# First loads in another order, a later wait for the constants, and twenty matmuls on zeros at the start of a fused attention and mixture-of-experts kernel

## The chip, the cores and the metric

The kernel runs on one core of a Trainium2 chip. The metric is device time in microseconds (us), the median of several executions. One execution was also taken by the hardware profiler; all rows below are from it.

Names used here: TensorE (PE, with PEld for its weight loads), VectorE (DVE), ScalarE (ACT), GpSimd (POOL), SyncE (SP, which here issues nearly all direct DMAs).

## The reference

Input are 4 x 1024 tokens of width 256. One layer of causal bucketed linear attention is followed by a layer norm, then a mixture of 8 experts (top 2) with a shared expert, then a second layer norm:

```python
qkv = x @ W_qkv.T                                # 16 heads of 16
q = softmax(q, -1) * 16 ** -0.5 ; k = exp(k)     # buckets of 64 tokens
context = cumsum over buckets of k^T v           # only earlier buckets are seen
attn = (q @ context) / max(q @ cumsum(k), 1e-6)
x = layernorm(x + attn @ W_out.T)
routing = softmax(x @ router_w.T + router_b) ; top 2, renormalised
y = gelu(x @ w1s.T + b1s) @ w2s.T + b2s          # shared expert
y = y + sum over the 2 chosen experts e of weight_e * ffn_e(x)
out = layernorm(x + y)
```

## The kernel before

The work has two large parts. Part A (to about 205 us of the span) handles attention, first layer norm and router logits, one step for each of 32 tiles of 128 tokens, pipelined over five steps of lag. Part B is the feed-forward work: tiles of 256 tokens through the shared expert and through slots that are gathered by expert. The change touches only the start of part A.

Precision is kept by splitting a float32 operand into a bfloat16 high part and a bfloat16 rest; a product is three bfloat16 matmuls. So, before the first projection, the query, key and value weights (`wqkv_f`, 128 x 2 x 768 in float32) have to be split: ACT or DVE writes the high part (`wqkv[0]`), DVE the rest (`wqkv[1]`). The token rows, transposed (`xT`), are split in the same way, the high part by ACT (L736), the rest by POOL (L1191).

The order of the work on each engine is the order in which the code is written; engines wait for each other through semaphores. There is one queue for SP's DMAs. At the start it holds, in this order: all of `wqkv_f` (768 KB, semaphore `s_wq`), the first rows `xT[0]` (256 KB), the constants `const` (452 KB: identity, mask, thresholds; `s_const`), a bias, the output weights, router weights, `b1`, and the first piece of the expert weights `stage[0]` (576 KB). In its step 0 SP then issues two more loads, waits until DVE has cleared the tile `zero` (`s_init` at 3, L365), stores zeros, and issues the load of `stage[1]` (L374).

DVE clears some tiles (L923 to L925), writes the high part and the rest of the query weights (L928, L930, the first increment of `s_init`), waits for ACT's high part of the key and value weights (L790) and writes their rest (L932, the second increment). It waits for the constants, makes four small tiles and two copies of them (L937, L939), clears `zero` (L940, the third increment), and enters its steps.

PE waits for `s_const` (L625) and the first increment of `s_init`, then runs steps. In step 0 it computes only the query projection into the bank `Q` (6 matmuls of 256 columns) and, after the second increment of `s_init` (L599), the key and value projection into the bank `KV` (6 matmuls of 512 columns), both at L559. Step 1 begins with `context` (L550), which needs ACT's three readings of `KV` (L778, L779, L780) and DVE's mask tile (L854); then it turns the query tile against the identity in the constants (L579), and projects the next tile. In its steps ACT also takes the query's exponential (L760) after DVE's maximum and subtraction (L875, L878), and converts the piece of expert weights in `stage` (L786), for which it waits until that is loaded. POOL's first split is followed by waits for the constants and a bias.

Of the kernel before, what the change touches and what calls it, by code (L numbers as in the profile page):

```python
# [26 lines left out]
P = 128  # L27
# [6 lines left out]
TOP = 2  # L34
# [53 lines left out]
def build(nc, xT_d, x_d, wqkv_d, wout_d, ffn_d, b1_d, b2_d, rw_d, const_d, out_d):  # L88
    with ExitStack() as ctx:
        def sb(name, shape, dt):  # L90
            return ctx.enter_context(nc.sbuf_tensor(name, shape, dt))
# [33 lines left out]

        region = sb("region", [P, REGION], F32)
# [75 lines left out]

        s_const, s_wq, s_w0, ld_b2s = sem("s_const"), sem("s_wq"), sem("s_w0"), sem("ld_b2s")
# [129 lines left out]
        def _(sp):  # L333
            sp.dma_start(wqkv_f, wqkv_d).then_inc(s_wq, 16)
            sp.dma_start(xT[0], xT_d[:, :, 0:TILE]).then_inc(ld_xT[0], 16)
            sp.dma_start(const[:], const_d).then_inc(s_const, 16)
# [202 lines left out]
        def _(pe):  # L539
# [33 lines left out]
            def step(t, k):  # L573
                if live(t, 1):
                    context(t - 1, (k - 1) % BT, 0)
                    wait(pe, s_expq, t)
                    wait(pe, s_qTe, t - 1)
                    for g in range(KC):
                        mm = pe.transpose(EQT[:, g * P:(g + 1) * P], eq[(k - 1) % 2][:, g * P:(g + 1) * P], ident)  # L579
                    mm.then_inc(s_eqT, 1)  # L580
# [44 lines left out]
            pe.wait_ge(s_const, 16)  # L625
# [105 lines left out]
        def _(act):  # L731
# [57 lines left out]
            act.wait_ge(s_wq, 16)  # L789
# [60 lines left out]
        def _(dve):  # L850
# [13 lines left out]

            def step(t, k):
# [7 lines left out]
                if live(t, 0):  # L873
                    wait(dve, s_q, t + 1)
                    dve.tensor_reduce(qmax, heads(Q[:, 0:D]), X, ALU.max).then_inc(s_qmax, 1)  # L875
                    wait(dve, s_qmax, t + 1)
                    wait(dve, s_expq, t)
                    dve.tensor_tensor(heads(qs), heads(Q[:, 0:D]), qmax.unsqueeze(2).to_broadcast([P, HEADS, HD]),  # L878
                                      ALU.subtract).then_inc(s_qsub, 1)
                if live(t, 5):  # L880
# [40 lines left out]

            for j in range(2):
# [11 lines left out]
            dve.wait_ge(s_const, 16)  # L934
            for j in range(2):
                for g in range(KC):
                    dve.tensor_scalar(mc[j][:, g, CW:NW], mask[:, P:CW], GUARD, None, ALU.mult)  # L937
            for k in range(TOP):
                dve.tensor_copy(pair[:, k, :, 0], const[:, C_TOK:C_TOK + TILES])  # L939
            dve.memset(zero[:], 0.0).then_inc(s_init, 1)  # L940
# [394 lines left out]
```

## Time and profile before

| | us |
|---|---|
| median of 3 runs | 791.03 (788.95 to 791.35) |
| the profiled execution, its own time | 791.41 |
| its span, first to last instruction | 789.5 |
| PE busy | 754.0 (96% of the span) |
| ACT busy | 465.4 (59%) |
| POOL busy | 398.4 (50%) |
| DVE busy | 372.1 (47%) |

The own time is 1.9 us above the span. The page's row of slices (40 equal ones) reads 4 for PE in the first slice and 9 in nearly all others: PE idles at the start, and seldom later. The columns of each view are told at its first group below.
### The profile page before, as it was taken

To read this page: it belongs to the slowest core of one execution; us is meant where nothing else is said; L and a number is where in the kernel's file an instruction comes from. 1 tells how busy PE (TensorE), PEld (TensorE's weight loads), DVE (VectorE), ACT (ScalarE), POOL (GpSimd) and SP (SyncE) were. 2 spreads that over 40 slices of the span, in tenths; PEclk is the share of its full clock that TensorE was granted. 3 is DMA by queue.
4 is the path that set the end of the run, shared out by engine and by line. 5 is a ranking of instruction groups with operands and counts; after the bars stand their busy time and mean duration, and the time that the engine had idled before them with its cause. 6 is when DMAs were issued, how large, how long until landed. Compare 5 with 4: busy or idle time off the path is not lost.

```text
span 789.5 us, 22426 instructions
## 1 busy us (share of the span) xinstructions
PE 754.0 (96%) x6508; PEld 625.3 (79%) x6509; DVE 372.1 (47%) x1025; ACT 465.4 (59%) x1045; POOL 398.4 (50%) x457
## 2 busy tenths in 40 slices
PE   4999999999799999999999999999999999999985
PEld 2777777777578888888888888888888888778875
DVE  3667666666574333334343333334333333333574
ACT  4787887877435555555555555555555545655664
POOL 2788888887238787023343433343333333223364
PEclk9999999999699999999999999999999999999998
DMA  7777777786349998334444334444333334333843
GB/s 228 222 260 239 258 228 249 236 256 199 121 120 281 251 276 227 75 49 67 67 67 59 55 59 60 67 67 67 59 57 60 59 59 68 46 52 62 234 124 117
DMA packets 135037, 106.71 MB, mean 135 GB/s; under 512 B 71376, under 2 KB 124368, under 8 KB 134992
## 3 DMA queue, kind: packets, MB, share of 16 engines
q1 hardware_dynamic: 121696, 88.37, 41.3%
q0 software_dynamic: 13296, 17.77, 13.7%
q8 instruction: 25, 0.41, 0.2%
q14 instruction: 20, 0.16, 0.1%
HBM read 49.73 MB, written 42.87 MB: 117 GB/s over the span
## 4 chain that ended last, share of the span: by engine, by line
PE 85%; DVE 7%; issue 3%; POOL 2%; ACT 2%; DMA 1%; SPq 0%; DVEq 0%; POOLq 0%; ACTq 0%
PE bank L650 28%; PE bank L669 27%; PE bank L559 8%; PE bank L550 5%; PE bank L697 4%; PE bank L683 3%; PE bank L619 3%; PE bank L609 3%; DVE region L1083 2%; PE bank L590 1%; DVE region L1127 1%; PE bank L570 1%; ACT region L803 1%; PE bank L579 1%; DMA const<-in_const 1%
## 5 line engine op out<-in xcount | busy, mean ns | idle before, releaser
L816 ACT ACTIVATE region<-bank,b 128x256 f32<-128x256 f32 (+1 forms) x448 | 202.8, 453 | 251.3 <-PE bank L650 186.8
L669 PE MATMUL bank<-weights,region 128*128 (+1 forms) x2256 | 257.6, 273 | 4.4 <-DVE region L1083 4.3
L650 PE MATMUL bank<-region,weights 128*128 128x256 bf16 x2256 | 259.2, 276 | 1.5 <-issue 0.4
L1083 DVE TENSOR_TENSOR region<-region 128x512 bf16<-128x512 f32 (+1 forms) x224 | 146.1, 652 | 230.3 <-ACT region L803 230.3
L650 PEld LDWEIGHTS bank<-region,weights 128*128 (+1 forms) x2256 | 219.7, 99 | 35.5 <-issue 5.1
L669 PEld LDWEIGHTS bank<-weights,region 128*128 128x128 bf16 x2256 | 218.0, 98 | 35.0 <-DVE region L1083 7.2
L1265 POOL DMA_INDIRECT residual_rows<-region,row_slot x71 | 113.9, 1604 | 145.1 <-DVE region L1115 128.7
L803 ACT ACTIVATE region<-region 128x512 bf16<-128x512 f32 (+1 forms) x224 | 131.7, 588 | 5.5 <-PE bank L669 3.7
L1250 POOL TENSOR_SCALAR row_slot<-mark,const 128x1 int32<-128x1 f32 x71 | 24.5, 350 | 125.5 <-DMA residual_rows<-region,row_slot 83.7
L559 PE MATMUL bank<-region 128*128 128x512 bf16 (+1 forms) x384 | 70.3, 335 | 8.3 <-DMA const<-in_const 8.3
L1196 POOL TENSOR_TENSOR weights<-region,weights 128x1152 f32 (+1 forms) x32 | 75.9, 2373 | 0.0
L1236 POOL DMA_INDIRECT slot_rows_split<-region,slot_i x64 | 66.3, 1036 | 18.1 <-issue 14.9
L559 PEld LDWEIGHTS bank<-region 128*128 128x128 bf16 x384 | 38.7, 106 | 26.8 <-DMA const<-in_const 8.0
L1111 DVE TENSOR_TENSOR region<-bank,region 128x256 f32<-128x256 f32 x71 | 27.1, 419 | 69.5 <-PE bank L669 68.8
L550 PE MATMUL bank<-region 128*128 128x136 f32 x256 | 46.2, 303 | 2.0 <-ACT region L780 1.4
L550 PEld LDWEIGHTS bank<-region 128*128 128x128 f32 x256 | 34.4, 191 | 16.4 <-issue 8.6
L697 PE MATMUL bank<-weights,region 128*128 x216 | 37.0, 283 | 4.2 <-issue 3.3
L683 PE MATMUL bank<-region,weights 128*128 128x128 bf16 x432 | 39.4, 223 | 0.9 <-ACT region L816 0.9
L683 PEld LDWEIGHTS bank<-region,weights 128*128 x432 | 31.9, 99 | 6.9 <-issue 1.5
L786 ACT ACTIVATE weights<-region 128x1152 f32 (+1 forms) x32 | 37.3, 1164 | 0.2 <-DMA region<-in_ffn 0.2
L760 ACT ACTIVATE region<-region 128x256 f32<-128x256 f32 x32 | 13.3, 417 | 36.5 <-DVE region L878 36.5
L619 PE MATMUL bank<-region 128*128 128x256 f32 x128 | 33.0, 380 | 0.6 <-ACT region L754 0.6
(127 smaller groups left out, 656.2 us busy)
## 6 DMA issues: line engine op xcount, KB each, us to landing
region<-in_ffn SPq DMA_DIRECT2D x32, 576.0 KB, 4.1
slot_rows_split<-zero SPq DMA_DIRECT2D x31, 286.5 KB, 3.9
region<-token_rows_split SPq DMA_DIRECT2D x16, 512.0 KB, 7.1
region<-residual_rows SPq DMA_DIRECT2D x27, 256.0 KB, 5.7
region<-in_b SPq DMA_DIRECT2D x40, 128.0 KB, 3.2
region<-in_xT SPq DMA_DIRECT2D x16, 256.0 KB, 4.2
region<-in_x SPq DMA_DIRECT2D x32, 128.0 KB, 4.0
token_rows_split<-region SPq DMA_DIRECT2D x32, 128.0 KB, 3.7
```

What stands on the lines that cost most here:

```text
L550: mm = pe.matmul(ctx_ps[:, g, :], ek[k % 2][r][:, g * P:(g + 1) * P], vx[k % 2][:, g, :], start=(k == 0 and r == 0 and g == 0), stop=(k == ...
L559: mm = pe.matmul(out, xs[k % 2][:, xp * KC + c, :], wqkv[wp][:, c, lo:hi], start=(n == 0 and c == 0), stop=(n == len(terms) - 1 and c == K ...
L650: mm = pe.matmul(H[f % 4][:, 0:TILE], weights(part * ALL_W + c * FF + f * P, P), XT[p][:, xpart * KC + c, :], start=(m == 0 and c == 0), s ...
L669: mm = pe.matmul(Y[h][:, 0:D], src[:, f, h * P:(h + 1) * P], w2, start=(f == 0 and part == 0 and src is hh), stop=(f == FC - 1 and src is hl))
L683: mm = pe.matmul(H[f % 4][:, 0:P], W[:, bass.ds(base + (part * ALL_W + c * FF + f * P), P)], XS[q % 4][:, xpart * KC + c, :], start=(m == ...
L697: mm = pe.matmul(Y[n % 2][:, 0:D], src[:, f, columns(n)], W[:, bass.ds(base + (part * ALL_W + KC * FF + f * D), D)], start=(f == 0 and par ...
L803: act.activation(hh[:, 2 * g:2 * g + 2, columns(n)], hf[g % 2][:, :, columns(n)], ACT.Copy)\
L816: act.activation(hf[f // 2 % 2][:, f % 2, columns(n)], H[f % 4][:, 0:width], ACT.Gelu_apprx_tanh, bias=bias).then_inc(s_g, 1)
L1083: dve.tensor_tensor(hl[:, 2 * g:2 * g + 2, columns(n)], hf[g % 2][:, :, columns(n)], hh[:, 2 * g:2 * g + 2, columns(n)], ALU.subtract).the ...
L1196: pool.tensor_tensor(w_part(t, 1), stage[k % 2], w_part(t, 0), ALU.subtract).then_inc(s_wl, 1)
L1236: pool.indirect_dma_start(slot_d, bass.IndirectOffsetOnAxis(ap=slot_i[:, c, k:k + 1], axis=0), sc_f[q][:, t, :], None).then_inc(st_sc[q], 16)
L1265: pool.indirect_dma_start(res_d, bass.IndirectOffsetOnAxis(ap=idx_s[p][:, h:h + 1], axis=0), yo[p][:, h, :], None, compute_op=ALU.add).the ...
```

## The change

SP's first loads become three: `xT[0]`, then columns 0 to 255 of `wqkv_f` (the query weights, 256 KB, `s_wq`), then the other 512 columns (key and value weights, 512 KB, with a semaphore of their own, `s_wkv`, for which ACT's L790 now waits). The rest of the queue follows as before. PE no longer waits for the constants ahead of its steps, but in step 1, ahead of the first matmul that reads the identity. DVE's work on the constants, with the wait for them and with the clearing of `zero`, moves from ahead of the steps into step 0, behind the query's maximum and subtraction. A new tile `idle` is cleared by DVE's first instruction, and PE, ahead of its steps, runs 20 matmuls of 256 columns on it; their result is written to a bank and never read.

```diff
         @block.sync
         def _(sp):
-            sp.dma_start(wqkv_f, wqkv_d).then_inc(s_wq, 16)
             sp.dma_start(xT[0], xT_d[:, :, 0:TILE]).then_inc(ld_xT[0], 16)
+            sp.dma_start(wqkv_f[:, :, 0:D], wqkv_d[:, :, 0:D]).then_inc(s_wq, 16)
+            sp.dma_start(wqkv_f[:, :, D:3 * D], wqkv_d[:, :, D:3 * D]).then_inc(s_wkv, 16)
             sp.dma_start(const[:], const_d).then_inc(s_const, 16)
...
                     context(t - 1, (k - 1) % BT, 0)
                     wait(pe, s_expq, t)
                     wait(pe, s_qTe, t - 1)
+                    if isinstance(t, int) and t == 1:
+                        pe.wait_ge(s_const, 16)
...
-            pe.wait_ge(s_const, 16)
+            pe.wait_ge(s_idle, 1)
+            for _ in range(20):
+                pe.matmul(X2B[:, 0:D], idle[:, 0:P], idle[:], start=True, stop=True)
             pe.wait_ge(s_init, 1)
             steps_A(pe, step)
...
             split_x(0, 0)
-            act.wait_ge(s_wq, 16)
+            act.wait_ge(s_wkv, 16)
             act.activation(wqkv[0][:, :, D:3 * D], wqkv_f[:, :, D:3 * D], ACT.Copy).then_inc(s_wqh, 1)
...
+            def constants():
+
+                dve.wait_ge(s_const, 16)
+                for j in range(2):
+                    for g in range(KC):
+                        dve.tensor_scalar(mc[j][:, g, CW:NW], mask[:, P:CW], GUARD, None, ALU.mult)
+                for k in range(TOP):
+                    dve.tensor_copy(pair[:, k, :, 0], const[:, C_TOK:C_TOK + TILES])
+                dve.memset(zero[:], 0.0).then_inc(s_init, 1)
...
                     dve.tensor_tensor(heads(qs), heads(Q[:, 0:D]), qmax.unsqueeze(2).to_broadcast([P, HEADS, HD]),
                                       ALU.subtract).then_inc(s_qsub, 1)
+                if isinstance(t, int) and t == 0:
+                    constants()
...
+            dve.memset(idle[:], 0.0).then_inc(s_idle, 1)
             for j in range(2):
                 dve.memset(vx[j][:, :, P:CW], 1.0)
```

On PE the start of the program reads as follows in the kernel before. A row is a line of code, the operation, what it writes and reads, its shape, how often, and the semaphores it waits for; L559 is the projection, L550 the context, L579 the turning of the query tile.

```order
L559 MATMUL bank<-region 128x256 [waits s_xl,s_init,s_const]
L559 MATMUL bank<-region 128x256 x5
L559 MATMUL bank<-region 128x512 [waits s_init]
L559 MATMUL bank<-region 128x512 x5
L550 MATMUL bank<-region 128x136 [waits s_vc,s_expk,s_mask]
L550 MATMUL bank<-region 128x136
L579 MATMUL bank<-const,region 128x128 [waits s_expq]
```

And in the changed kernel, where the numbers of the lines have moved: L632 is the matmul on zeros, L562 the projection, L553 the context, L584 the turning.

```order
L632 MATMUL bank<-idle 128x256 [waits s_idle]
L632 MATMUL bank<-idle 128x256 x19
L562 MATMUL bank<-region 128x256 [waits s_xl,s_init]
L562 MATMUL bank<-region 128x256 x5
L562 MATMUL bank<-region 128x512 [waits s_init]
L562 MATMUL bank<-region 128x512 x5
L553 MATMUL bank<-region 128x136 [waits s_vc,s_expk,s_mask]
L553 MATMUL bank<-region 128x136
L584 MATMUL bank<-const,region 128x128 [waits s_const,s_expq]
```

The wait for the constants has moved from the first projection to the first turning; the two waits on `s_init`, one ahead of each projection, stand where they stood.

On DVE, from the split of the query weights to the first reading of a context, before:

```order
L928 CAST region<-region 128x2x256 [waits s_wq]
L930 TENSOR_TENSOR region<-region 128x2x256 [waits s_r]
L932 TENSOR_TENSOR region<-region 128x2x512 [waits s_wqh]
L937 TENSOR_SCALAR region<-const 128x8 [waits s_const]
L937 TENSOR_SCALAR region<-const 128x8 x3
L939 COPY pair<-const 128x32 x2
L940 MEMSET zero 128x573
L875 TENSOR_REDUCE region<-bank 128x16 [waits s_q]
L878 TENSOR_TENSOR region<-bank,region 128x256 [waits s_qmax]
L854 MEMSET region 128x2x136
L856 TENSOR_TENSOR region<-bank,const 128x2x136 [waits s_ctx]
```

In the changed kernel, where L948, L950 and L952 are the three parts of the weights' split, L892 and L895 the query's maximum and subtraction, and L861 the clearing of the mask tile:

```order
L948 CAST region<-region 128x2x256 [waits s_wq]
L950 TENSOR_TENSOR region<-region 128x2x256 [waits s_r]
L952 TENSOR_TENSOR region<-region 128x2x512 [waits s_wqh]
L892 TENSOR_REDUCE region<-bank 128x16 [waits s_q]
L895 TENSOR_TENSOR region<-bank,region 128x256 [waits s_qmax]
L877 TENSOR_SCALAR region<-const 128x8 [waits s_const]
L877 TENSOR_SCALAR region<-const 128x8 x3
L879 COPY pair<-const 128x32 x2
L880 MEMSET zero 128x573
L861 MEMSET region 128x2x136
L863 TENSOR_TENSOR region<-bank,const 128x2x136 [waits s_ctx]
```

The seven instructions on the constants and on `zero` have moved behind the query's two; the rest of the key and value weights still stands ahead of both.

## Rows read from the trace of the kernel before

**Rows 1.** Chain of waits, start of the span: start us, us, what.
```profile
1.90 6.34 DMA const<-in_const
...
8.28 4.04 PE bank L559 x12
...
12.34 0.38 ACT region L778
...
13.67 1.25 PE bank L550 x4
14.92 0.43 PE bank L579 x2
15.34 2.79 PE bank L559 x12
18.13 0.65 PE bank L609 x8
...
21.14 1.95 PE bank L559 x12
```
**Rows 2.** Waits from 40 to 92 us: us in total, times, longest.
```profile
ACT weights L786 <- DMA region<-in_ffn: 0.2, 1, 0.2
```
**Rows 3.** Timeline to 20 us: start, us, engine, line, tiles, count [idle before <-releaser].
```profile
0.79 0.07 DVE L923 MEMSET region<- 128x16 f32 x1 [0.79 <-PEq L1329]
...
5.23 0.43 DVE L928 CAST region<-region 128x512 bf16<-128x512 f32 x1 [2.89 <-DMA region<-in_wqkvT]
5.69 0.69 DVE L930 TENSOR_TENSOR region<-region 128x512 bf16<-128x512 f32 x1
6.38 0.42 ACT L736 ACTIVATE region<-region 128x256 bf16<-128x256 f32 x1 [4.39 <-DMA region<-in_xT]
6.70 1.04 ACT L790 ACTIVATE region<-region 128x1024 bf16<-128x1024 f32 x1
6.88 0.67 POOL L1191 TENSOR_TENSOR region<-region 128x256 bf16<-128x256 f32 x1 [6.46 <-ACT region L736]
7.78 1.23 DVE L932 TENSOR_TENSOR region<-region 128x1024 bf16<-128x1024 f32 x1 [1.40 <-ACT region L790]
...
9.53 0.54 DVE L940 MEMSET zero<- 128x573 f32 x1
9.98 0.36 DVE L875 TENSOR_REDUCE region<-bank 128x16 f32<-128x256 f32 x1
...
10.81 0.28 DVE L854 MEMSET region<- 128x272 f32 x1
...
19.25 1.16 ACT L786 ACTIVATE weights<-region 128x1152 bf16<-128x1152 f32 x1
```
**Rows 4.** DMA issues at 4.55, 10.09 and 11.05 us: size, us to landing.
```profile
region<-in_ffn SPq DMA_DIRECT2D x1, 576.0 KB, 7.5
...
residual_rows<-zero SPq DMA_DIRECT2D x1, 256.0 KB, 3.2
...
region<-in_ffn SPq DMA_DIRECT2D x1, 576.0 KB, 5.7
```
**Rows 5.** Window view, first loads: busy by engine, granted clock, DMA share, GB/s.
```profile
5.00:6.00 1.00, 0.00 (x0) 0.00 (x0) 0.74 (x2) 0.00 (x0) 0.00 (x0) 1.00 0.37 96
```
**Rows 6.** Groups by form, 8 to 13 us: busy us, mean ns.
```profile
L559 PE MATMUL bank<-region 128*128 128x512 bf16 x6 | 2.8, 634 | 0.0
```
**Rows 7.** Groups by form, 21 to 23.5 us.
```profile
L559 PE MATMUL bank<-region 128*128 128x512 bf16 x6 | 1.5, 379 | 0.0
```
**Rows 8.** PE's timeline around 211 us.
```profile
205.64 6.28 PE L650 MATMUL bank<-region,weights 128*128 128x256 bf16 x30 [0.26 <-DVE logits L884]
213.79 0.70 PE L657 MATMUL bank<-region,const 128*128 128x256 f32 x2 [1.87 <-DVE region L986]
```
**Rows 9.** Window view of the same stretch; the first busy number is PE's.
```profile
210.00:212.00 2.00, 1.92 (x11) 1.16 (x9) 1.83 (x6) 1.16 (x3) 0.00 (x0) 0.63 1.02 350
...
214.00:216.00 2.00, 2.00 (x11) 1.48 (x11) 1.12 (x4) 0.75 (x2) 0.00 (x0) 0.72 0.00 0
```

More of the change, by code:

```diff
@@ L123, in build @@
         mask = const[:, C_MASK:C_MASK + CW]
+        idle = sb("idle", [P, D], HALF)
         region = sb("region", [P, REGION], F32)
@@ L201, in build @@
         PRE, TOT = bank[4], bank[5]
+        s_idle, s_wkv = sem("s_idle"), sem("s_wkv")
         s_const, s_wq, s_w0, ld_b2s = sem("s_const"), sem("s_wq"), sem("s_w0"), sem("ld_b2s")
@@ L933, in _ @@
                 .then_inc(s_init, 1)
[L934 to L940, printed above, removed]
             steps_A(dve, step)
```

## The prediction

> **What bounds the kernel now.** I read the busy table and the slices first: PE is busy 96% of the span, and its only weak slice at this end is the first. The chain of waits says what that slice is made of [rows 1]. The constants land at 8.24 (1.90 + 6.34), PE projects the first tile from 8.28 to 12.32, ACT empties the bank until 13.5, and from 13.67 on PE is on the chain with short breaks. Is all that follows tied to PE? The waits in the steady steps say so [rows 2]: ACT waited for a weight piece once in nine steps, 0.2 us. So PE's work of step 1, at 13.67, is the mark to follow: what it starts earlier or later the whole kernel should end earlier or later, until another resource takes over. DMA queue and POOL are not tight enough there to absorb a few us, except as told below.
>
> The clock is the second bound of this stretch. The key and value projection, 6 matmuls of 512 columns, took 2.8 us at a mean of 634 ns [rows 6], and 1.5 us at 379 ns later [rows 7]: the first is the 1.2 GHz level, the second 2.4 GHz. The projection of step 1, 12 matmuls, took 2.79 us against 1.95 in step 2 [rows 1]. The excess of 0.84 us is what 1.68 us at the low level cost, so the clock rose at 15.34 + 1.68 = 17.0, 3.3 us after PE took up work at 13.67. The 4.04 us of work that ended at 12.32 had not raised it in time to help.
>
> **The loads.** Before, 768 KB of weights landed at 5.2 and the rows, last of 1,024 KB, at 6.38 [rows 3]. The change asks for the same 1,024 KB in another order, so its last part, the key and value weights, takes the place of the rows: I take 6.4. The first 256 KB, the rows, are issued at about 0.7 and need 3.2 us like the 256 KB store on a quiet queue [rows 4]: 3.9. Behind them come the query weights; of the 2.5 us to 6.4 a third is theirs: 4.7 to 4.9. Bounds for the last part: in 5 to 6 us the queue moved only 96 GB/s, at a share of 0.37 [rows 5]; were that pause of some 0.8 us gone, it lands at 5.6. If instead each 256 KB needs the 1.16 us that lay between the weights' and the rows' landing (6.38 - 5.22), three of them after 3.9 make 7.4. The third issue on SP's queue costs it about half a us, and the queue behind it is not delayed by that, since it had loads waiting.
>
> The Trainium skill's "DMA: Bandwidth & Descriptors", section "Anatomy of one DMA", fits a transfer as 2.0 us plus bytes over 436 GB/s; by that, an estimate from the page, the three would all have landed near 5.1, earlier than my lower end. The trace speaks against it as a forecast here: the 768 KB alone landed 4.5 us after its issue, where the fit gives 3.8.
>
> **The query projection.** Rows: 3.9, ACT 0.42 and POOL 0.67 [rows 3], ready by 5.1. Weights: 4.8, then DVE's cast and subtraction, 5.23 to 6.38 before, 1.15: ready at 6.0. So PE starts it at 6.0 to 6.1, 2.2 us sooner than 8.28. That is the visible gain and, I say, not the one that counts.
>
> **The key and value projection.** It needs ACT's 1.04 us (L790) and after it DVE's 1.23 us (L932). Before, ACT began at 6.70 only because it split the rows first, and DVE ended at 9.01 [rows 3]; PE was still in the query projection, which kept it until 12.32 - 2.8 = 9.5. Now ACT begins at 6.45, ends 7.5; DVE 7.55 to 8.8. PE can start at 8.8. So of the wait for constants only 0.7 us was worth having: what is late next is the split of the key and value weights. By the bounds of the load, 8.0 to 9.8: a gain of 1.5, or a loss of 0.3.
>
> **DVE's moved work.** The query's maximum and subtraction were 0.83 us (9.98 to 10.81) and the work on constants 1.06 us (9.01 to 10.07); the mask tile is cleared in 0.28 [rows 3]. In the new order: 8.8 + 0.85 + 1.1 + 0.3 = 11.05, against 11.09 before. PE's context needs it at 13 (below). The cover is 1.9 us, and even a landing of the constants at 9.7 in place of 8.2 would cost nothing, since DVE gets to them at 9.65; at the high clock the cover is 0.6 us. Cost: nothing. `zero` is ready at 10.8 in place of 10.07, which holds SP's two stores and behind them the load of `stage[1]`: issued at 11.8 rather than 11.05, landing 5.7 later [rows 4], 17.5; ACT wants it at 19.25 [rows 3] less the gain of 0.7, so 18.55. It is covered by 1.0 us. Queued behind POOL's wait for constants is its split of the second half of the rows, needed at 13 or so and done before 11. The constants in step 1 have landed four us before PE asks.
>
> **The twenty matmuls.** The clearing of `idle` costs DVE at most 0.27 us like a neighbour of its size class (0.07 for the smallest, 0.54 for `zero`) from 0.79 on, so PE starts at about 1.05. A matmul of 256 columns at the low level takes half of a 512 one: 2.8 us less the last one's tail, 0.2, over six is 0.43, so 0.21; 20 are 4.3 us, ending 5.3, ahead of the projection at 6.0. They delay nothing. Do they raise the clock? PE worked 4.04 us from 8.28 without relief, 3.3 us from 13.67 with it, and from 205.64 on it worked without a break while the level stayed low until, from the 0.63 in 210 to 212, some 11.5 [rows 8, 9] (0.63 is 0.26 of the slice at the high level, 0.52 us before 212). That is 3.3 in one case and 5.8 in the other, so 4.3 us succeed about as often as not. And do they keep it? After them PE idles 0.7 us, projects the query in 0.65 us at the high level or 1.3 at the low one, and idles again from 6.7 or 7.3 to 8.8. In the trace a pause of 1.87 us before 213.79 [rows 8] was enough: 214 to 216 has 0.72 [rows 9], so the level fell again at about 214.9, one us after work resumed, though it had risen only at 211.5. The new pauses are 0.7 and 2.1 us with 0.65 us of work between. I expect the level to be low again for most of the key and value projection whether or not it rose. The gain from the twenty is then nil.
>
> The Trainium skill, "TensorE: Matmul & The Clock Gate", section "What's actually happening", adds that one kernel's count of slow matmuls at its start differs from one execution to the next. No single trace can show that; it would make any such early effect vary in the runs.
>
> **The sum.** Key and value projection starts 0.7 us sooner, its duration and ACT's three readings unchanged (2.8 + 1.35), so context starts at 12.95 in place of 13.67; the clock rises 3.3 us into that stretch as before; all else moves along. 791.41 - 0.7 = 790.7. The own time lies 0.4 above the median of the runs, so the median after may come somewhat lower than this; I leave the forecast at 790.7 for the next reason. The rise of the clock is not fixed: if it took 5.8 us as at 205.64, the additional 2.5 us at the low level cost 1.25 us.
>
> **Rivals.** (1) The twenty raise the clock and it stays up. Then the key and value projection takes 1.5 in place of 2.8 us, context starts at 11.65, and the stretch from 13.67 to 18.13, 4.46 us, shrinks to 0.7 (context at the high level, as half of 1.25 with its tail) + 0.22 + 1.95 = 2.87, 1.6 less. In all 0.7 + 1.3 + 1.6 = 3.6: 787.8. Late next would be the weight pieces: `stage[0]` landed at 12.05 [rows 4], ACT would want it at 11.5; `stage[1]` at 17.5, wanted at 15.65. ACT would stall 0.5 and 1.9 us there, which delays PE only by what exceeds about 1.8 us, next to nothing. For it: 4.3 us of work is more than 3.3. Against it: the fall at 214.9. (2) The loads land sooner, at the lower bound 5.6 or where the page's fit has them: gain 1.5, 789.9. Against it: the landings of the trace. (3) Slower than before: the query projection leaves the long stretch of work that PE had in one piece, 4.04 us before 12.32, and stands alone; work on the key and value part is 2.8 us between two pauses, and the clock rises late in or after step 1's projection. Price 0.5 us for each us by which the rise comes later than 3.3 us after the start of the step. With the 5.8 of rows 8 and 9 it is 1.25 against the gain of 0.7: 791.9. It decides from 1.4 us later on; to be slower by 0.3% it would need 6.8 us later. (4) The key and value weights land at 7.4 since small rows move slowly: 791.7. (5) The change doesn't do what it says, because the twenty end before anything real can use the clock: that is part of the forecast itself.
>
> **How the numbers follow.** Forecast 0.60, rival (1) 0.14, (2) 0.08, (3) 0.12, (4) 0.06. A measurement of this kernel can tell about 0.3%, 2.4 us, from no change: 788.7 to 793.4 around the median. Only (1) lies beyond it. To its 0.14 I add 0.04 for (2) together with a favourable clock: faster 0.18. Slower, by (3) with (4) and something not seen, 0.07. Within: 0.75. The forecast's own range is 789.9 to 791.9, the ends of the load bound and of the clock's rise; taking in rival (1), which is more than a tenth, the range is 787.8 to 792.4, the upper end being (3) and (4) in part together.
>
> **What would show it.** Right: the first 256-column projection near 6.0 and the 512-column ones near 8.8, behind DVE's rest of the weights, at a mean above 600 ns; context near 12.95; step 2's projection 0.7 earlier than 21.14; then the same offset at 60 and at 190 us. Wrong: a mean near 380 ns for the 512-column matmuls (rival 1); ACT's cast of the key and value weights at 5.7 (2) or after 7 (4); slow matmuls still in step 2 (3); or an offset that changes between 60 and 190 us, which would mean that PE is not what ties this part.

## The result, and the profile after

The changed kernel takes 792.81 us, median of 22 runs (790.54 to 793.77); the kernel before, in the same series, 790.83 (788.95 to 791.69, 22 runs). The ratio is 1.0026, with a 95% interval of 1.0018 to 1.0034: slower, by 2.0 us. That is above the forecast of 790.7 and above the end of the range, 792.4.

The profiled execution of the changed kernel took 791.75 us, 0.3 more than that of before (791.41); its span is 789.9 us against 789.5. Both groups of runs spread over some 3 us, and this execution is among the quicker ones of its kernel, while that of before is among the slower ones of its own. So these two traces alone hide most of the difference.

The timeline of the changed kernel, from its start to the end of step 1 (columns as in [rows 3]; L632 is the matmul on zeros, L562 the projection, L743 and L797 ACT's split of the rows and of the key and value weights, L948, L950 and L952 DVE's part, L877 and L880 the work on constants and the clearing of `zero`, L553 the context, L614 the first product that follows step 1's projection):

```profile
1.03 4.45 PE L632 MATMUL bank<-idle 128*128 128x256 bf16 x20 [1.03 <-DVE idle L941]
...
3.89 0.42 ACT L743 ACTIVATE region<-region 128x256 bf16<-128x256 f32 x1 [1.89 <-DMA region<-in_xT]
...
4.56 0.78 DVE L948 CAST region<-region 128x512 bf16<-128x512 f32 x1 [2.08 <-DMA region<-in_wqkvT]
...
6.12 1.05 PE L562 MATMUL bank<-region 128*128 128x256 bf16 x6 [0.64 <-DVE region L950]
...
8.21 1.06 ACT L797 ACTIVATE region<-region 128x1024 bf16<-128x1024 f32 x1 [3.91 <-DMA region<-in_wqkvT]
...
9.30 1.23 DVE L952 TENSOR_TENSOR region<-region 128x1024 bf16<-128x1024 f32 x1 [3.24 <-ACT region L797]
...
10.59 2.74 PE L562 MATMUL bank<-region 128*128 128x512 bf16 x6 [3.42 <-DVE region L952]
...
11.24 0.38 DVE L877 TENSOR_SCALAR region<-const 128x8 f32<-128x8 f32 x4
...
12.39 0.28 DVE L861 MEMSET region<- 128x272 f32 x1
...
14.70 0.70 PE L553 MATMUL bank<-region 128*128 128x136 f32 x4 [1.37 <-ACT region L787]
...
17.50 0.72 PE L614 MATMUL bank<-region 128*64 128x144 f32 x8
```

Read it from the waits in brackets. The twenty matmuls end at 5.48, the query projection starts at 6.12. But ACT waited 3.91 us for the key and value weights, which landed at 8.2; everything behind them slid, and PE sat idle for 3.42 us in front of the key and value projection. It began at 10.59, where before it began at 9.5 [rows 1, 6], and step 1's context at 14.70, where before it was 13.67 [rows 1].

The window view of the same stretch shows the clock (the first busy number is PE's; the number behind POOL's, 1.00 in the first line, is the granted clock):

```profile
8.00:10.00 2.00, 0.00 (x0) 0.00 (x0) 0.70 (x1) 1.36 (x2) 0.18 (x1) 1.00 0.96 305
10.00:12.00 2.00, 1.41 (x4) 0.59 (x5) 1.90 (x10) 0.42 (x1) 1.06 (x1) 0.51 0.81 301
12.00:14.00 2.00, 1.33 (x4) 0.15 (x1) 0.67 (x2) 0.61 (x2) 0.00 (x0) 0.64 0.38 133
14.00:16.00 2.00, 1.30 (x11) 1.27 (x12) 0.44 (x1) 1.93 (x5) 0.00 (x0) 1.00 1.05 300
```

The level had risen behind the twenty: the six matmuls of the query projection took 1.05 us, where they take 1.46 in the traces without the twenty. PE was idle in all of 8 to 10, and the level was 1.2 GHz again for the key and value projection (0.51), the one stretch of work of that size before step 1. In this execution it was up again for step 1, which therefore ran from context to product (the first matmul of L614) in 2.80 us, where the trace of before took 4.39 on its timeline (13.67 to 18.06). That is why this trace is, at that point, 0.6 us ahead of the first trace of before, although it started step 1 a us later.

At the other end of the program, near 740 us, PE waits for DVE (L1096), which waited 3.8 us for rows of the residual to be loaded again:

```profile
741.74 1.49 PE L676 MATMUL bank<-weights,region 128*128 128x256 bf16 x12 [0.59 <-DVE region L1096]
```

In the trace of before PE had no wait at this place. The lead of the start, 0.3 us by then, turned into a lag of 0.3.

### The profile page after: what moved, and what is told of

Same layout as the page of the kernel before. It is cut to its first block and busy times, and to the rows that moved or that the text cites. A ratio compares the mean times of both kernels' runs of the same rounds, so it can differ in the third digit from the quotient of the medians.

```text
span 789.9 us, 22453 instructions
## 1 busy us (share of the span) xinstructions
PE 754.5 (96%) x6512; PEld 627.7 (79%) x6529; DVE 372.9 (47%) x1026; ACT 465.2 (59%) x1045; POOL 400.6 (51%) x457
## 5 line engine op out<-in xcount | busy, mean ns | idle before, releaser
L1096 DVE TENSOR_TENSOR region<-region 128x512 bf16<-128x512 f32 (+1 forms) x224 | 146.2, 653 | 230.2 <-ACT region L810 230.1
L562 PE MATMUL bank<-region 128*128 128x256 bf16 (+1 forms) x368 | 68.2, 328 | 4.8 <-DVE region L952 3.4
L562 PEld LDWEIGHTS bank<-region 128*128 128x128 bf16 x384 | 37.9, 104 | 23.0 <-DVE region L952 3.7
L553 PE MATMUL bank<-region 128*128 128x136 f32 x256 | 45.7, 301 | 2.0 <-ACT region L787 1.4
L553 PEld LDWEIGHTS bank<-region 128*128 128x128 f32 x256 | 33.9, 189 | 16.6 <-issue 8.6
L767 ACT ACTIVATE region<-region 128x256 f32<-128x256 f32 x32 | 13.3, 417 | 35.3 <-DVE region L895 35.3
```

The costliest lines, as they stand in the source:

```text
L553: mm = pe.matmul(ctx_ps[:, g, :], ek[k % 2][r][:, g * P:(g + 1) * P], vx[k % 2][:, g, :], start=(k == 0 and r == 0 and g == 0), stop=(k == ...
L562: mm = pe.matmul(out, xs[k % 2][:, xp * KC + c, :], wqkv[wp][:, c, lo:hi], start=(n == 0 and c == 0), stop=(n == len(terms) - 1 and c == K ...
L1096: dve.tensor_tensor(hl[:, 2 * g:2 * g + 2, columns(n)], hf[g % 2][:, :, columns(n)], hh[:, 2 * g:2 * g + 2, columns(n)], ALU.subtract).the ...
```

## The experiments

Three questions came out of this. Is it the late landing of the key and value weights? Is it the clock? And what is the wait near 740 us? In the tables "product" is the time at which the first matmul of step 1 behind its projection starts (L609 before, L614 here); it measures how late the start of the kernel left PE (18.06 in the first trace of before on its timeline; the chain [rows 1] has 18.13). There are 18 traces, each of a single execution; ratios are to runs of before on the same chip in the same job.

**The twenty alone.** PE, from the kernel before:

```diff
+            pe.wait_ge(s_idle, 1)
+            for _ in range(20):
+                pe.matmul(X2B[:, 0:D], idle[:, 0:P], idle[:], start=True, stop=True)
             pe.wait_ge(s_const, 16)
             pe.wait_ge(s_init, 1)
```

> The kernel before with only the twenty matmuls on zeros (PE still waits for the constants after them; loads and constants in the old order). Theory L (the loss is the late landing of the key and value weights, 8.2 us in the trace of the changed kernel, which moves the start of step 1 from 13.67 to 14.70): nothing of that is here, so the median is that of before within 0.5 us, 790.3 to 791.3, and the projection of the first tile starts near 8.3. Theory C (the loss comes from the clock: the twenty raise it early, at 6.7 us, it falls again, and then has to be earned again later at worse moments): this kernel shows the loss of about 2 us, 792 to 793.

Measured: median 790.58 against 789.53, ratio 1.0012 (1.0001 to 1.0022), between the two theories. The window view of this trace:

```profile
4.00:6.00 2.00, 0.69 (x7) 1.00 0.94 209
6.00:8.00 2.00, 0.00 (x0) 0.79 0.83 283
8.00:10.00 2.00, 1.78 (x8) 0.50 1.04 377
```

Here only PE's own busy time is listed, then the clock. The twenty took 3.65 us in this trace, 4.45 in the one above, so the clock had risen within them; it fell in the pause that followed (0.79, then 0.50), before the first real matmul. So the twenty as such bring nothing: they end too early for the constants that PE still waits for.

**The changed kernel without the twenty.** The rest stays.

```diff
-            pe.wait_ge(s_idle, 1)
-            for _ in range(20):
-                pe.matmul(X2B[:, 0:D], idle[:, 0:P], idle[:], start=True, stop=True)
             pe.wait_ge(s_init, 1)
...
-            dve.memset(idle[:], 0.0).then_inc(s_idle, 1)
```

> The changed kernel without the twenty matmuls and their tile. Theory L: the loss stays, and the clock is low in step 1, so step 1 starts at 14.7 and step 2 at about 22: 1 us later than before; median 792 to 793.5, at or above the changed kernel. Theory C: the loss is gone, median 790 to 791.3.

Measured: median 791.46, ratio 1.0017 (1.0005 to 1.0030), between the ranges of the two theories. Most of the loss stays, so it does not hang on the twenty. In this trace the weights landed at 8.4 and the product started at 17.71; in a second one, below, at 7.9 and 18.84.

**Only the constants later.** From the kernel of the last experiment, the loads put back:

```diff
-            sp.dma_start(xT[0], xT_d[:, :, 0:TILE]).then_inc(ld_xT[0], 16)
-            sp.dma_start(wqkv_f[:, :, 0:D], wqkv_d[:, :, 0:D]).then_inc(s_wq, 16)
-            sp.dma_start(wqkv_f[:, :, D:3 * D], wqkv_d[:, :, D:3 * D]).then_inc(s_wkv, 16)
+            sp.dma_start(wqkv_f, wqkv_d).then_inc(s_wq, 16)
+            sp.dma_start(xT[0], xT_d[:, :, 0:TILE]).then_inc(ld_xT[0], 16)
...
-            act.wait_ge(s_wkv, 16)
+            act.wait_ge(s_wq, 16)
```

> Only the wait for the constants is moved, on PE and on DVE, with DVE's work on them and the clearing of the zero tile; loads in the old order and no twenty matmuls. Theory L: key and value weights land at 5.2 and are split by 9.0 or a little earlier, the rows at 6.4, so PE projects queries from 7.6 and keys and values from 9.0, half a us sooner than before: median 790.0 to 790.8. Rival Z (the later clearing of the zero tile and what SP queues behind it, the stores of zeros and the load of the second weight piece, cost the 2 us): median 792 or more.

Measured: 789.15, ratio 0.9995 (0.9984 to 1.0007), no difference that can be told. PE projects from 7.62, in one piece of 4.10 us to 11.7; the later clearing of `zero` (to 11.05 here) costs nothing visible. The rival that put the loss on SP's stores and the second weight piece falls. This kernel and the one before it differ in the first loads alone and ran in the same job: 789.15 against 791.46, with intervals of the ratio that meet at 1.0005 to 1.0007. Of the parts of the change it is the new loads that cost most.

**Rows first, the weights in one load.**

```diff
             sp.dma_start(xT[0], xT_d[:, :, 0:TILE]).then_inc(ld_xT[0], 16)
-            sp.dma_start(wqkv_f[:, :, 0:D], wqkv_d[:, :, 0:D]).then_inc(s_wq, 16)
-            sp.dma_start(wqkv_f[:, :, D:3 * D], wqkv_d[:, :, D:3 * D]).then_inc(s_wkv, 16)
+            sp.dma_start(wqkv_f, wqkv_d).then_inc(s_wq, 16)
...
-            act.wait_ge(s_wkv, 16)
+            act.wait_ge(s_wq, 16)
```

> The changed kernel, with the weights in one load of 768 KB behind the rows, in place of 256 and 512 KB. Theory L, if the splitting into smaller rows and the third load is what made the slice land at 8.2: it lands at 6.4 to 6.8, step 1 starts near 13.3, median about 1.5 us under the changed kernel, 790.5 to 791.5. If the landing depends on the amount of data ahead and not on the form of the loads, it lands at 8 again and the time is that of the changed kernel, 792.3 to 793.3. Theory C: the time is that of the changed kernel in either case.

Measured: 790.44, ratio 1.0007 (0.9998 to 1.0016), 0.0019 under the changed kernel's, as theory L has it. All 768 KB landed at 6.0:

```profile
6.04 1.06 ACT L796 ACTIVATE region<-region 128x1024 bf16<-128x1024 f32 x1 [1.94 <-DMA region<-in_wqkvT]
```

The same bytes behind the same rows land at 6.0 in one load, and in the split form, in the seven traces that have it without a filled gap, at 6.8, 7.2, 7.7, 7.9, 8.2, 8.4 and 8.5. The split is what is late. Two things differ in it, and no run separates them: the key and value weights are issued as a third load, at 2.10 us in place of 1.46, and they are read in rows shorter than those of the whole. It is not that the bytes ahead fill the time: up to 8.2 us the first trace of the change moved 211 GB/s in the mean, some 1,700 KB, where all three loads are 1,024 KB. Bytes of later loads had passed the last ones of the key and value weights. The Trainium skill, "DMA: Bandwidth & Descriptors", section "Bandwidth", gives for loads issued by GpSimd the rule to batch them to 1 MiB or more. These loads are issued by SP; the traces agree in kind, by 0.8 to 2.5 us at 768 KB.

**The gap filled.** In the changed kernel, 24 more matmuls on zeros between the two projections of step 0.

```diff
                     project(Q[:, 0:D], k, 0, D).then_inc(s_q, 1)
+                    if isinstance(t, int) and t == 0:
+                        for _ in range(24):
+                            pe.matmul(X2B[:, 0:D], idle[:, 0:P], idle[:], start=True, stop=True)
```

> The changed kernel, with 24 more matmuls on zeros between the query projection and the key and value projection of the first tile, where PE idled 3.4 us for the weights that landed at 8.2. Theory C: the clock, once up, stays up, the key and value projection starts near 10.6 at the high level (under 400 ns a matmul), step 1 starts near 13.4 and step 2's projection near 19.2; the slow executions of the changed kernel (792.6 to 793.8) disappear and the median is 2 us or more under it. If the loss is all in the landing of the loads (theory L alone): PE's clock is not what differs, and the median stays within 1 us of the changed kernel, 1 to 2 us above before.

Measured: median 789.50 (788.75 to 790.23), ratio 0.9990 (0.9981 to 0.9999). The loss is gone; the slowest run is under the fastest of the changed kernel. Its PE:

```profile
6.70 2.78 PE L604 MATMUL bank<-idle 128*128 128x256 bf16 x24
...
10.00 1.24 PE L562 MATMUL bank<-region 128*128 128x512 bf16 x5 [0.53 <-DVE region L955]
12.62 0.70 PE L553 MATMUL bank<-region 128*128 128x136 f32 x4 [1.37 <-ACT region L790]
...
15.41 0.72 PE L617 MATMUL bank<-region 128*64 128x144 f32 x8
```

The weights landed at 7.4, within the span of the others, so the loads were not helped. What changed is that the projection ran at the high level (1.24 us for the five recorded of its six matmuls, against 2.74 for six) and step 1 too. The product starts at 15.41. This shows what the high level in that projection is worth, 1.3 us, more than the late weights cost. It does not show that the loss came from the clock, since the first trace of before had the low level there as well.

**One load, and 32 matmuls on zeros.** The one-load kernel with `range(32)`, so that PE has work until its first projection.

> Rows first, then all weights in one load of 768 KB, and 32 matmuls on zeros in place of 20, so that PE works without a break from 1.0 us to the first projection (near 7.3). Theory C (what the start costs is set by where the clock rises, and a pause makes it fall back): the clock rises by about 8 us and stays, the 512-column matmuls take under 400 ns, step 1 starts near 11.1, step 2's projection near 17 to 17.5 in place of 20.97, and all later steps 3 to 4 us sooner; median 3 us or more under before in the same runs. Rival F (something else takes the time back: ACT waits for the weight pieces, or later stages absorb it): step 2 sooner, but the median within 1 us of before.

Measured: median 788.28 (8 runs), ratio 0.9976 (0.9965 to 0.9988), 1.7 us under before, where theory C asked for 3 or more. The product starts at 14.13, and PE is 3.9 us ahead of the first trace of before at step 2 and 3.5 at 187 us. Here the start does what was hoped of the change. A part was given back: near 740 us this trace loses 1.1 us.

**Two kernels again, for second traces.** The changed kernel:

> The changed kernel once more, for a second trace. Theory C: where its time is above 792.5, the trace shows the clock rising early, falling again and staying low through all of step 1, so that step 2's projection starts after 21.5; where it is below 792, as in the first trace, step 2 starts near 20.5.

It took 794.95 us, more than any of the 22 measured runs (at most 793.77), and on another chip. Its window view, and below it PE's timeline:

```profile
8.00:10.00 2.00, 0.81 (x2) 0.28 (x3) 1.97 (x6) 0.22 (x2) 0.00 (x0) 0.50 0.93 265
10.00:12.00 2.00, 1.93 (x5) 0.45 (x3) 1.21 (x7) 0.41 (x2) 0.67 (x1) 0.50 0.92 338
12.00:14.00 2.00, 0.70 (x3) 0.73 (x4) 0.00 (x0) 1.75 (x4) 0.00 (x0) 0.50 1.09 338
14.00:16.00 2.00, 2.00 (x11) 1.60 (x10) 0.44 (x1) 1.20 (x3) 0.23 (x1) 0.50 0.94 282
```

```profile
13.30 1.24 PE L553 MATMUL bank<-region 128*128 128x136 f32 x4 [1.37 <-ACT region L787]
...
18.28 0.72 PE L614 MATMUL bank<-region 128*64 128x144 f32 x8
...
744.43 3.92 PE L676 MATMUL bank<-weights,region 128*128 128x256 bf16 x19 [2.40 <-DVE region L1096]
```

The level is 1.2 GHz from the first of the four windows through all of step 1, which takes 4.98 us from context to product; the weights had landed at 6.8 here. The other loss is at the end: PE waits 2.40 us for DVE, which waited for the reloads. Of the 3.2 us by which it is longer than the first trace of the change, the start explains 0.8 and this wait 1.8 (2.40 against 0.59); 0.65 more follow at once, where the granted clock is 0.70 in 744 to 746 us and 0.50 in 746 to 748.

The kernel before:

> The kernel before once more, for a second trace. Theory C: its fast half (near 789) has a clock that rises within or right after the first projection, so step 2 starts near 19.5; its slow half (near 791) is the first trace, 20.97. Rival T: both halves start step 2 at the same time, and the 1.7 us between them arise at the end of the kernel or at the passage between its two parts.

It took 789.36 us:

```profile
7.95 3.62 PE L559 MATMUL bank<-region 128*128 128x256 bf16 x12 [7.95 <-DMA const<-in_const]
12.94 0.70 PE L550 MATMUL bank<-region 128*128 128x136 f32 x4 [1.37 <-ACT region L780]
...
15.74 0.72 PE L609 MATMUL bank<-region 128*64 128x144 f32 x8
```

The projection of the first tile took 3.62 us in place of 4.04 [rows 1], so the clock rose within it, and step 1 took 2.80 us from context to product in place of 4.39. The two traces, 789.36 and 791.41, part here: PE is 2.3 us ahead of the first at step 2, and ACT and PE 2.1 at the end. So rival T does not hold for this pair. The trace on which the prediction stood was one in which the clock had risen late.

**Does the tile's place matter?** Of the ten traces so far the six with the tile `idle` took longer for the reloads at the end (6.5 us or more) than the four without it. Four kernels test it: the tile alone, ahead of `region`; and the twenty alone, the change, and the one-load kernel with 32, each with the tile behind `region`:

```diff
-        idle = sb("idle", [P, D], HALF)
         region = sb("region", [P, REGION], F32)
+        idle = sb("idle", [P, D], HALF)
```

> The kernel before, with only the tile idle declared ahead of the large tile region and never used, which moves region by 512 bytes in each partition. In ten traces the six with this tile took 6.5 to 8.2 us to issue the 11 reloads of residual rows near the end and 11.5 to 13.3 us from the last indirect add to the last of these reloads, the four without it 5.6 to 6.4 and 10.4 to 10.8. Theory S (the tile's place in memory slows these transfers): 6.5 us or more and 11.5 us or more here too, median 0.5 to 1 us over before. Rival: chance or the chip; then 5.6 to 6.4 us, and the median is that of before.

> The twenty matmuls alone (loads and constants in the old order), with their tile declared behind region, so that region stays where it was. Theory S: the 11 reloads take 5.6 to 6.4 us, and the time is within 0.5 us of before, where the same kernel with the tile ahead of region took 1 us more. Theory C adds that the twenty leave the clock low in the first projection (512-column matmuls at 634 ns). Rival: the twenty matmuls themselves cost the 1 us; then it is still there.

> The changed kernel with its tile declared behind region. Theory S: the reloads take 5.6 to 6.4 us, and the median is 0.5 to 1 us under the changed kernel, leaving about 1.2 us over before, which is the start alone (key and value weights late, clock fallen back). Rival: the whole 2 us remain.

> Rows, then all weights in one load, 32 matmuls on zeros, constants late, and the tile behind region. Theory S with C: step 2 projects near 17.3, the reloads take 5.6 to 6.4 us, and the median is 2.5 to 3.5 us under before, about 0.8 under the same kernel with the tile ahead of region (whose ratio was 0.9976). Rival: no better than that, ratio 0.997 to 0.998.

| kernel | median, us | ratio | the 11 reloads, us |
|---|---|---|---|
| tile only | 790.48 | 0.9997 (0.9988 to 1.0007) | 6.16 |
| twenty, tile behind | 790.56 | 1.0005 (0.9995 to 1.0016) | 6.41 |
| change, tile behind | 791.99 | 1.0020 (1.0008 to 1.0032) | 6.88 |
| one load and 32, tile behind | 788.01 | 0.9967 (0.9955 to 0.9979) | 6.78 |

The tile alone does nothing. The change with its tile behind is still 0.2% over before; its interval includes 1.0026, and its reloads are no quicker. Theory S falls. The intervals of the last row (6 runs) and of the same kernel with its tile ahead (0.9965 to 0.9988) overlap as well. The last kernel has the lowest median of all, 2.2 us under before. PE at its start:

```profile
7.20 0.83 PE L561 MATMUL bank<-region 128*128 128x256 bf16 x6 [0.21 <-DVE region L949]
8.36 1.47 PE L561 MATMUL bank<-region 128*128 128x512 bf16 x6 [0.33 <-DVE region L951]
11.19 0.70 PE L552 MATMUL bank<-region 128*128 128x136 f32 x4 [1.37 <-ACT region L786]
...
13.99 0.72 PE L613 MATMUL bank<-region 128*64 128x144 f32 x8
```

Both waits of PE are under 0.4 us, and six 512-column matmuls take 1.47 us. The kernel of the second row (twenty, tile behind) shows a pause through which the clock stayed up:

```profile
8.44 0.81 PE L561 MATMUL bank<-region 128*128 128x256 bf16 x6 [2.95 <-POOL region L1197]
...
9.80 2.74 PE L561 MATMUL bank<-region 128*128 128x512 bf16 x6 [0.55 <-DVE region L938]
```

After a pause of 2.95 us the query projection runs at the high level (0.81 us). The level falls at about 9.1 (the granted clock is 1.00 in 8.8 to 9.0, 0.84 in 9.0 to 9.2 and 0.50 in 9.2 to 9.4), and the key and value projection takes 2.74 us.

**What the slow end hangs on.** Four more traces: the twenty behind all of PE's other work; the changed kernel twice; and once more the change without the twenty. The first:

```diff
             tail_tiles(pe, lambda i, p: tile(i, p, None))
+            pe.wait_ge(s_idle, 1)
+            for _ in range(20):
+                pe.matmul(X2B[:, 0:D], idle[:, 0:P], idle[:], start=True, stop=True)
```

> The kernel before, with the twenty matmuls on zeros and their tile, but put behind all of PE's other work, where no one waits for them. In all eight traces with matmuls on zeros at the start, 11.2 to 13.3 us passed from the last indirect add to the last reload of residual rows near the end; in the six without them, 10.4 to 10.8. Theory P (it is the longer program, wherever the instructions stand, that shifts something): 11.1 us or more here. Theory E (their being run at the start changes the later timing): 10.4 to 10.9 us.

> The changed kernel, a third trace. If the slow end belongs to it, 11.2 us or more from the last indirect add to the last reload, and ACT's step there late by 0.6 to 2.4 us as in the first two; the start as in one of the two: step 2 at 20.5 or 21.3. If the end was chance, 10.4 to 10.9 us.

> The changed kernel, a fourth trace, to the same end as the third: 11.2 us or more against 10.4 to 10.9, and whether its time above 792.5 comes with a step 2 at 21.3 or with a loss at the end.

> The changed kernel without the twenty, a second trace. Key and value weights land at 8 or later again, step 1 starts after 14.5; the end takes 10.4 to 10.9 us from the last add to the last reload. Its slow executions (791.4 to 793.3) need a clock that stays low in step 1: then step 2 projects at 21.5 or later.

| trace | own time | K/V weights cast from | product | 11 reloads | PE's loss near 740 |
|---|---|---|---|---|---|
| twenty at the end | 789.68 | 6.85 | 15.52 | 5.72 | none |
| changed, third | 792.19 | 8.52 | 17.80 | 6.55 | 0.7 |
| changed, fourth | 790.29 | 7.66 | 16.94 | 7.00 | none |
| change without twenty, second | 793.05 | 7.92 | 18.84 | 5.87 | none |

In the trace with the twenty at the end PE loses nothing, and the reloads are quick, as theory E had it. Over all 18 traces: the eleven with matmuls on zeros at the start took 6.4 to 8.2 us for SP to issue the 11 reloads, the seven without took 5.6 to 6.4. In four of the eleven (0.6, 0.7, 1.1 and 2.4 us) it cost PE time; in none of the seven. Three of these four are traces of the changed kernel. The two groups touch, though. The rows of SP's issues of both first traces, before and after:

```profile
733.98 6.37 SPq L507 DMA_DIRECT2D region<-residual_rows  x11
```

```profile
734.35 6.54 SPq L510 DMA_DIRECT2D region<-residual_rows  x11
```

And two of the seven, the tile alone and the second trace of the change without the twenty, lose 0.7 to 0.8 us a little later, where PE waits for another load; the first of them, and then the second:

```profile
757.36 5.41 PE L651 MATMUL bank<-region,weights 128*128 128x256 bf16 x48 [0.60 <-DMA region<-token_rows_split]
```

```profile
760.13 5.42 PE L654 MATMUL bank<-region,weights 128*128 128x256 bf16 x48 [0.54 <-DMA region<-token_rows_split]
```

How work on PE in the first 5 us can slow transfers 730 us later I can't say. It is a coincidence of traces, with no mechanism shown, and waits for loads near the end come in both groups.

## Why the prediction was wrong

The forecast was a gain of 0.7 us. The measurement is a loss of 2.0. Step by step:

**The steady part ties to PE: right.** The offset at the product of step 1 is carried to the end of part A within 0.4 us in each trace compared (0.6 ahead at step 2 and 0.4 at 187 us in the first trace of the change). That these 0.6 us are close to the 0.7 forecast is luck: step 1 began 1.0 us later than before, not 0.7 sooner, and the clock rose earlier than in the trace of before.

**The query projection at 6.0 to 6.1: right**, 6.12. So was the twenty's end, 5.3 (5.48), and that the gain of this step is not the one that counts.

**The key and value weights at 6.4: wrong.** This is the step that failed first. I took the last of 1,024 KB to land where the last of 1,024 KB had landed, with 7.4 as the upper bound. In the four traces of the changed kernel the cast starts at 6.82, 7.66, 8.21 and 8.52: three are above the bound. All 768 KB of weights in one load behind the same rows land at 6.0. The split itself was put at nothing in the term that I took, and nothing in the trace showed the weights in two loads. The key and value projection started at 10.59 in place of 8.8 (9.19 to 10.89 in the four). The page's fit that the prediction set beside this, 2.0 us plus bytes over 436 GB/s, is stated in the Trainium skill for loads that GpSimd issues ("DMA: Bandwidth & Descriptors", "Anatomy of one DMA"); its 5.1 lies further off still.

**The clock during that projection: right.** It was low in all traces of the change, 630 ns a matmul, as forecast. The query projection in front took 0.83 to 1.05 us in three of the four traces of the changed kernel and 1.46 in the fourth, so the level had mostly risen and was down again in time; the twenty gained nothing.

**The base of the comparison: one case of two.** I took the trace of before, in which the clock rose 3.3 us into step 1, as what the kernel before does. Its second trace had it up within the first projection. So the start has to be compared over several traces:

| | loads and constants as before, no matmul on zeros at the start (4 traces) | the change (5, one with its tile behind) |
|---|---|---|
| context of step 1 | 13.67, 12.94, 13.81, 12.72; mean 13.3 | 14.70, 13.30, 15.00, 14.14, 13.70; mean 14.2 |
| product | 18.06, 15.74, 16.61, 15.52; mean 16.5 | 17.50, 18.28, 17.80, 16.94, 16.50; mean 17.4 |

The start costs 0.9 us on average, where by the first trace of each it seemed to gain 0.6. All of it stands ahead of the context: from there to the product both kinds take 3.2 us in the mean, 2.80 in each trace but one (4.39 in the first of before, 4.98 in the second of the change). Rival (3), to which I gave 0.12, put the loss on a clock that rises late in or after step 1. That happened in one of five traces of the change, and in one of four of the others, so it is not what parts them here. A part of its reasoning did come true. Where PE projects the first tile in one piece, the clock rose within it in two of the four (3.62 and 3.48 us in place of 4.02 or more), and in the five of the change, where the query part goes to 6.1 and PE idles between, the key and value part ran at the low level throughout (2.74). By an estimate from these rows that is 0.25 of the 0.9 us. The other 0.6 to 0.7 are the key and value projection that ends later because its weights are late: rival (4), stronger than I had priced it. (In rival (3) I also wrote 6.8 us where its own price gives 5.4: 793.4 less 790.7, at 0.5 us each.)

**All else moves along: wrong in the last tenth.** In the five traces with the change the reloads near 740 us cost PE 0.6, 2.4, 0.7, 0 and 0 us, 0.7 in the mean, and most of that is one execution. With the start that gives 1.6 of the 2.0 us. Five traces are few for such a sum, and it is not shown that they stand for the runs: 14 of the 22 runs of the changed kernel took 792.6 us or more, of its own four traces only the one of 794.95. The change without the twenty had no such wait in either of its traces, and its median was still 1.0017. How the 2.0 us divide between the start and the end stays open. The low stretches of the clock later on add to the scatter: the trace with the twenty at the end is 2.3 us ahead of the first of before at 204 us and 1.8 at 230. No rival of mine was at that end.

**DVE's moved work and the constants: right in kind.** Clearing the mask tile ended at 12.67 rather than the 11.05 that I had worked out, since it is behind the key and value weights, still 2 us ahead of the context. The waits moved alone cost nothing (0.9995).

**The range** ended at 792.4, below the 792.81 measured. It took 7.4 for the latest landing of the weights, where 8.5 was seen, it added (3) and (4) only in part, and it held nothing for the end of the program.

The Trainium skill's "TensorE: Matmul & The Clock Gate", section "What's actually happening", was cited for the count of slow matmuls that differs from one execution to the next. The second traces agree: with the same program step 1 took 4.39 and 2.80 us from context to product. I had used it to say that a single trace can't show this, and then reasoned from a single trace.

## What to carry to other kernels

A first piece of work that starts sooner is worth nothing when its second input comes late. It also breaks one run of PE work into two with a pause: the clock rose within the whole in two of the four traces of before and its like, and the second part ran at the low level in all seven traces that had it alone and unfilled. If the start is to be warmed, the filler has to reach to the real work and through its gaps, and the loads stay in few large pieces: one load and 32 matmuls gave 0.9976 and 0.9967. Before forecasting an early effect of 1 us from a trace, look at how the runs spread. The first three of before were 788.95, 791.03 and 791.35, and two of its traces, 789.36 and 791.41, part at the start by where the clock rises.

## What the runs showed of the hardware

Splitting one 768 KB load into 256 and 512 KB, at the queue's start behind 256 KB, made its last part land 0.8 to 2.5 us later than one load did, and with the same program it landed anywhere from 6.8 to 8.5. The clock fell in a pause of PE of 2.2 us in one trace and of 3.5 in another; it stayed up through one of 2.95 in a third and fell 0.7 us after work resumed. It stayed up through pauses of 1.4 us (the wait for ACT's readings in the filled and the 32 kernel). So the length of a pause alone did not tell. Reloads near the end took 6.4 us or more to issue in all eleven traces with extra PE work at the start and 6.4 or less in the other seven, which stays open.
